# Idle products out, a stacked 128-row spread, and a sooner wait in a two-layer transformer kernel

**Profile.** One profiled execution on the slowest core, in us unless ns is written; L12 is line 12 of the kernel. 1 busy time (PEld: TensorE's weight loads), 2 busy tenths in 40 slices (PEclk: granted clock), 3 DMA queues, 4 the chain that ended last, 5 costly groups with the idle time before them and its releaser, 6 DMA issues.

```text
span 146.6 us, 4594 instructions; the slowest of 8 cores (145.4 to 146.6 us)
## 1 busy us (share of the span) xinstructions
PE 123.8 (84%) x1623; PEld 82.5 (56%) x1623; DVE 82.8 (56%) x214; ACT 85.3 (58%) x180; POOL 47.0 (32%) x79
## 2 busy tenths in 40 slices
PE   5996688888676499999998999998977799999980
PEld 5573554647524467365553344433345599999970
DVE  1668878692377862647684677772144643333363
ACT  4066699781453661753688777789417905444450
POOL 7250767476992028296222211311001000000000
PEclk9999999999568557999999999999999999999998
DMA  3870999142000002004167910000000000000001
GB/s 110 198 175 10 258 223 259 16 64 49 5 0 4 4 2 65 0 6 125 36 166 238 338 76 0 4 0 0 4 0 2 0 0 7 0 0 0 0 4 38
DMA packets 8848, 9.13 MB, mean 62 GB/s; under 512 B 4762, under 2 KB 7450, under 8 KB 8314
## 3 DMA queue, kind: packets, MB, share of 16 engines
q1 hardware_dynamic: 8682, 8.77, 22.7%
q10 hardware_dynamic: 144, 0.06, 0.2%
HBM read 7.85 MB, written 0.98 MB: 60 GB/s over the span
## 4 chain that ended last, share of the span: by engine, by line
PE 60%; ACT 16%; DVE 12%; issue 9%; DVEq 1%; ACTq 0%
PE ps L998 9%; PE ps L981 7%; PE ps L827 6%; PE ps L812 5%; PE ps L785 5%; PE ps L550 5%; PE ps L587 3%; PE ps L871 2%; ACT probs L1223 2%; ACT ex L1114 2%; PE ps L733 2%; PE ps L849 2%; PE ps L685 2%; PE ps L700 1%; ACT M L1060 1%
## 5 line engine op out<-in xcount | busy, mean ns | idle before, releaser
L1530 DVE TENSOR_REDUCE neg_max<-ps 128x2 f32<-128x1024 f32 x16 | 19.3, 1223 | 7.1 <-PE ps L785 7.1
L1223 ACT ACTIVATE probs<-ps 128x512 f32<-128x512 f32 x32 | 18.4, 596 | 3.8 <-PE ps L812 3.0
L1251 ACT ACTIVATE Z<-ps,late_sb 128x256 f32<-128x256 f32 x32 | 13.3, 471 | 12.5 <-PE ps L981 12.3
L998 PE MATMUL ps<-w_sb,Z 128*128 128x128 f32 x128 | 15.5, 276 | 1.1 <-ACT Z L1251 1.1
L998 PEld LDWEIGHTS ps<-w_sb,Z 128*128 128x128 f32 x128 | 15.3, 192 | 1.7 <-issue 1.4
L981 PE MATMUL ps<-M,w_sb 128*128 128x256 f32 x64 | 15.0, 381 | 0.0
L1619 DVE SCALAR_TENSOR_TENSOR sq<-ps,weight,sq 128x128 f32<-128x128 f32 x16 | 5.6, 351 | 15.1 <-PE ps L998 15.1
L550 PE MATMUL ps<-idle 128*128 128x512 bf16 x41 | 13.8, 472 | 0.0
L812 PE MATMUL ps<-Qs,states 128*128 128x256 bf16 x64 | 11.8, 274 | 0.9 <-ACT Qs L1211 0.3
L981 PEld LDWEIGHTS ps<-M,w_sb 128*128 128x128 f32 x64 | 11.6, 190 | 1.3
L827 PE MATMUL ps<-probs,Qblk 128*32 128x256 f32 x128 | 10.0, 389 | 0.0
(11 more groups left out here) (222 smaller groups left out, 244.6 us busy)
## 6 DMA issues: line engine op xcount, KB each, us to landing
w_sb<-w SPq DMA_DIRECT2D x4, 1024.0 KB, 10.9
states<-k_scratch SPq DMA_DIRECT2D x2, 288.0 KB
b_sb<-b SPq DMA_DIRECT2D x1, 512.0 KB, 4.8
k_scratch<-U SPq DMA_DIRECT2D x3, 128.0 KB
late_sb<-late SPq DMA_DIRECT2D x1, 347.0 KB, 6.5
Qs<-q_scratch SPq DMA_DIRECT2D x2, 144.0 KB
xT_sb<-xT SPq DMA_DIRECT2D x1, 256.0 KB, 3.0
x<-x_rows SPq DMA_DIRECT2D x1, 256.0 KB, 3.8
```

The source lines that it names most:

```text
L998: mm = nc.tensor.matmul(ps[:, down_banks(x)[q], 0:P], hidden[:, x % 2, f, q * P:(q + 1) * P], w2[:, x, f, :], start=f == 0, stop=f == FF_B ...
L1223: nc.scalar.activation(probs[:, g % 2, k, j:j + 2, :].rearrange("p j t -> p (j t)"), ps[:, TILE_BANKS[k % 2], :], ACT.Exp).then_inc(s_prob ...
L1251: nc.scalar.activation(hidden[:, x % 2, f, :], ps[:, bank, c:c + OWN], ACT.Gelu_apprx_tanh, bias=late[:, n:n + 1]).then_inc(s_gelu, 1)
L1530: nc.vector.tensor_reduce(neg_max[:, p % 2, j * NQ:(j + 1) * NQ], ps[:, 2 * (u % 2):2 * (u % 2) + 2, :], AX, ALU.max, negate=True).then_in ...
```

**Starting point.**

| | before |
|---|---|
| median of 3 runs | 149.95 us (148.42 to 587.86) |
| the profiled execution | 148.17 us |
| its span on the slowest core | 146.6 us |
| TensorE busy | 123.8 us (84%), 1623 products |
| ScalarE, VectorE, GpSimd busy | 85.3, 82.8, 47.0 us |
| idle products (`warm`, L550) | 41, 13.8 us busy |
| share of the chain that ended last: TensorE, ScalarE, VectorE, issue | 60%, 16%, 12%, 9% |

**Reference program.**

```python
def layer_norm(x, w, b, eps=1e-05):
    mu = jnp.mean(x, axis=-1, keepdims=True)
    var = jnp.mean(jnp.square(x - mu), axis=-1, keepdims=True)
    return (x - mu) * lax.rsqrt(var + eps) * w + b

def attention(x, w_qkv, b_qkv, w_o, b_o):          # 16 heads, dh = 8
    q, k, v = jnp.split(x @ w_qkv + b_qkv, 3, axis=-1)
    ...
    scores = jnp.einsum('bqhd,bkhd->bhqk', q, k) / jnp.sqrt(dh)
    probs = jax.nn.softmax(scores, axis=-1)
    ctx = jnp.einsum('bhqk,bkhd->bqhd', probs, v).reshape(B, T, D)
    return ctx @ w_o + b_o

def moe_ff(x, w_gate, w1, b1, w2, b2):             # 8 experts, top 2
    probs = jax.nn.softmax(t @ w_gate, axis=-1)
    tw, ti = lax.top_k(probs, TOP_K)
    tw = tw / jnp.sum(tw, axis=-1, keepdims=True)
    for e in range(N_EXPERTS):
        we = jnp.sum(jnp.where(ti == e, tw, 0.0), axis=-1)
        out = out + we[:, None] * (jax.nn.gelu(t @ w1[e] + b1[e]) @ w2[e] + b2[e])

x = _layernorm(x + layer0(x))                      # the states and the first attention
h = x + attention(layer_norm(x, ln1_w, ln1_b), w_qkv, b_qkv, w_o, b_o)
x = _layernorm(x + h + moe_ff(layer_norm(h, ln2_w, ln2_b), w_gate, w1, b1, w2, b2))
```

**Modification.** From the first layer norm on, all `warm` calls have 0 products: 25 of the 41. The high and the middle part of 64 key channels now stand in the two halves of 128 rows, so that a head is spread by two products (high and middle together, then low) where there were three. Only units 0 and 1 are spread so. The rows of units 2 and 3 come from a projection of their own (512 columns, keys in the lower 64 rows, queries in the upper), are copied by ScalarE, and are split by GpSimd in four instructions over 128x512 elements, before GpSimd's splits of the maxima. The three pairs of stores now hold units 2 and 3 alone. GpSimd's `x1` and `h` move behind its third split of maxima. The first `down` waits for an earlier step of the expert weights.

```diff
-        WARM = (5, 0, 6, 0, 3, 2, 7, 0, 6, 7, 2, 2, 1, 2)
+        WARM = (5, 0, 6, 0, 3, 2, 0, 0, 0, 0, 0, 2, 0, 0)
...
-            for g in range(SPREAD):
-                r = slice(MD * HPU * g, MD * HPU * (g + 1))
-                sp.dma_start(row_of[r, g, :], a["row_of"]).then_inc(d_spread, 16)
...
+            for half, g in product(range(STACKED), range(SPREAD)):
+                at = HALF * half + MD * HPU * g
+                sp.dma_start(row_of[at:at + MD * HPU, g, :], a["row_of"][half]).then_inc(d_spread, 16)
+
+            for n in range(PARTS):
+                sp.wait_ge(s_parts_kq, n + 1)
+                sp.dma_start(k_scratch[SPREAD:, n].rearrange("g d j t -> g (d j) t"), parts_kq[0:HALF, n, :]).then_inc(s_k_stored, 16)
+                sp.dma_start(q_scratch[SPREAD:, :, n].rearrange("g d j t -> (g d) j t"),
+                             parts_kq[HALF:P, n, 0:OWN]).then_inc(s_q_stored, 16)
...
-            pool.wait_ge(s_rstd1, 1)
-            for q in range(NQ):
-                ins = nc.gpsimd.tensor_scalar(x1[:, q, :], y0[:, q, :], moments[:, q, 0:1], rstd[:, q:q + 1], ALU.subtract,
-                                              ALU.mult)
-            then(ins)
-            nc.gpsimd.tensor_tensor(h[:], x1[:], l("bias_o").unsqueeze(1).to_broadcast([P, NQ, E]),
-                                    ALU.add).then_inc(s_hbase, 1)
+            pool.wait_ge(s_kq, 1)
+            nc.gpsimd.tensor_tensor(parts_kq[:, 0, :], rows_kq[:], ones[:].to_broadcast([P, S]), ALU.mult).then_inc(s_parts_kq, 1)
+            pool.wait_ge(s_parts_kq, 1)
+            then(nc.gpsimd.tensor_tensor(rest_kq[:], rows_kq[:], parts_kq[:, 0, :], ALU.subtract))
+            nc.gpsimd.tensor_tensor(parts_kq[:, 1, :], rest_kq[:], ones[:].to_broadcast([P, S]), ALU.mult).then_inc(s_parts_kq, 1)
+            pool.wait_ge(s_parts_kq, 2)
+            nc.gpsimd.tensor_tensor(parts_kq[:, 2, :], rest_kq[:], parts_kq[:, 1, :], ALU.subtract).then_inc(s_parts_kq, 1)
...
             for p in range(PAIRS):
                 split_max(p)
+                if p == 2:
+                    base()
...
             nc.tensor.matmul(ps[:, 7, 0:OWN], w_qkv2[:, 0:E], xnT[:, 0:OWN], start=True, stop=True).then_inc(s_q_ps, 1)
+            nc.tensor.matmul(ps[:, KQ_BANK, :], w_qkv2[:, 3 * E:], xnT[:], start=True, stop=True).then_inc(s_k_ps, 1)
...
+                if u == 0:
+                    pe.wait_ge(s_kq, 1)
...
+            def spread(out, g, kind, j, n, stack, low):
+
+                if n == HIGH:
+                    return nc.tensor.matmul(out, row_of_b[:, g, kind, j, HIGH, :], stack, start=True, stop=False)
+                return nc.tensor.matmul(out, row_of_b[:, g, kind, j, LOW, :], low, start=False, stop=True)
...
-                for n in range(PARTS):
-                    mm = nc.tensor.matmul(ps[0:K_ROWS, bank, :], row_of_b[:, 1, 0, j, n, :], parts_k[:, n, :],
-                                          start=n == 0, stop=n == PARTS - 1)
+                for n in (HIGH, LOW):
+                    mm = spread(ps[0:K_ROWS, bank, :], 1, 0, j, n, stack_k[:], low_k[:])
...
-                    pe.wait_ge(s_weight, 1)
+                    pe.wait_ge(s_tilt, 1)
...
             act.wait_ge(s_rest_k, 1)
-            nc.scalar.activation(parts_k[:, 1, :], rest_k[:], ACT.Copy).then_inc(s_mid_k, 1)
+            nc.scalar.activation(stack_k[HALF:P], rest_k[HALF:P], ACT.Copy).then_inc(s_mid_k, 1)
+            act.wait_ge(s_k_ps, 2)
+            nc.scalar.activation(rows_kq[:], ps[:, KQ_BANK, :], ACT.Identity, bias=l("bias_kq2")).then_inc(s_kq, 1)
...
-            remainder(rest_q[:], ps[:, 7, 0:OWN], bias_q2[:], parts_q[:, 0, :])
-            remainder(parts_q[:, 1, :], ps[:, 7, 0:OWN], bias_q2[:], parts_q[:, 0, :]).then_inc(s_mid_q, 1)
+            then(remainder(rest_q[:], ps[:, 7, 0:OWN], bias_q2[:], stack_q[:]))
+            remainder(stack_q[low], ps[low, 7, 0:OWN], bias_q2[low], stack_q[low]).then_inc(s_mid_q, 1)
...
-            then(nc.vector.tensor_tensor(left[:], left[:], wide(best[:]), ALU.mult))
+            nc.vector.tensor_tensor(left[:], left[:], wide(best[:]), ALU.mult).then_inc(s_tilt, 1)
+            dve.wait_ge(s_tilt, 1)
```

More of the change, by code:

```diff
@@ L52 @@
 PARTS = 3
+STACKED = 2
 K_ROWS = PARTS * PARTS * MD
@@ L131, in two_layers @@
         ident_b, idle = sb("ident_b", [P, P], BF16), sb("idle", [P, 512], BF16)
-        w_qkv2, w_o = sb("w_qkv2_sb", [P, 3 * E]), sb("w_o_sb", [P, E])
+        w_qkv2, w_o = sb("w_qkv2_sb", [P, 4 * E]), sb("w_o_sb", [P, E])
         w1, w2 = sb("w1_sb", [P, N_EXP, FF]), sb("w2_sb", [P, N_EXP, FF_BLK, E])
@@ L172, in two_layers @@
         Vblk = sb("Vblk", [P, NT, ROWS_Y, QD, COLS_X])
-        (row_of,) = within(Vblk, (SPREAD, HPU * PARTS * K_ROWS))
-        (row_of_b,) = within(Vblk, (SPREAD, 2, HPU, PARTS, K_ROWS), dt=BF16)
+        (row_of,) = within(Vblk, (SPREAD, HPU * STACKED * K_ROWS))
+        (row_of_b,) = within(Vblk, (SPREAD, 2, HPU, STACKED, K_ROWS), dt=BF16)
         Qblk = sb("Qblk", [P, QH, NT, P])
@@ L189, in two_layers @@
         bias_q2 = sb("bias_q2", [P, 1])
-        parts_q, parts_k = within(U3, (PARTS, OWN), (PARTS, S), dt=BF16)
+        stack_q, low_q, stack_k, low_k, parts_kq = within(U3, (OWN,), (OWN,), (S,), (S,), (PARTS, S), dt=BF16)
+        rows_kq, rest_kq = within(ex, (S,), (S,))
         Qs = sb("Qs", [P, UNITS, HPU, OWN], BF16)
@@ L211, in two_layers @@
         d_spread = sem("d_spread")
-        d_b2 = sem("d_b2")
         s_vst = [sem(f"s_vst{k}") for k in range(2)]
@@ L231, in two_layers @@
         s_y0, s_stats, s_var1, s_rstd1, s_rstd2, s_xn, s_ln = sems("s_y0 s_stats s_var1 s_rstd1 s_rstd2 s_xn s_ln")
[L232 to L235, removed]
+        (s_xnT_ps, s_xnT, s_const2, s_k_ps, s_q_ps, s_v2_ps, s_hi_k, s_hi_q, s_mid_k, s_lo_k, s_mid_q, s_lo_q,
+         s_k_stored, s_q_stored, s_clear, s_v2) = sems(
+            """s_xnT_ps s_xnT s_const2 s_k_ps s_q_ps s_v2_ps s_hi_k s_hi_q s_mid_k s_lo_k s_mid_q s_lo_q
+            s_k_stored s_q_stored s_clear s_v2""")
         s_load = {g: sem(f"s_load_{g}") for g in range(SPREAD, UNITS)}
-        s_keys_ps, s_keys, s_queries_ps, s_queries, s_queries_late, s_rest_k = sems(
-            "s_keys_ps s_keys s_queries_ps s_queries s_queries_late s_rest_k")
+        s_keys_ps, s_keys, s_queries_ps, s_queries, s_queries_late, s_rest_k, s_kq, s_parts_kq = sems(
+            "s_keys_ps s_keys s_queries_ps s_queries s_queries_late s_rest_k s_kq s_parts_kq")
         s_keys1_ps, s_keys1, s_queries1_ps, s_queries1 = sems("s_keys1_ps s_keys1 s_queries1_ps s_queries1")
@@ L243, in two_layers @@
             s_hbase s_h""")
-        (s_var3, s_std3, s_hn, s_hT_ps, s_hT, s_gate, s_gmax, s_gexp, s_weight, s_accbase, s_bias, s_up, s_gelu,
+        (s_var3, s_std3, s_hn, s_hT_ps, s_hT, s_gate, s_gmax, s_gexp, s_tilt, s_weight, s_accbase, s_bias, s_up, s_gelu,
          s_down, s_acc, s_var4, s_std4, s_result, s_out) = sems(
-            """s_var3 s_std3 s_hn s_hT_ps s_hT s_gate s_gmax s_gexp s_weight s_accbase s_bias s_up s_gelu
+            """s_var3 s_std3 s_hn s_hT_ps s_hT s_gate s_gmax s_gexp s_tilt s_weight s_accbase s_bias s_up s_gelu
             s_down s_acc s_var4 s_std4 s_result s_out""")
@@ L319, in down_banks @@
             return DOWN_BANKS[x % 2]
-        TILE_BANKS, MAX_BANK, CTX_BANK = (4, 5), 7, 6
+        TILE_BANKS, MAX_BANK, CTX_BANK, KQ_BANK = (4, 5), 7, 6, 1
         CTXT_BANKS, H_BANKS, HT_BANKS, IDLE_BANK = (0, 2), (1, 3), (7, 5), 4
         FETCH_PAD = 72
-        WARM = (5, 0, 6, 0, 3, 2, 7, 0, 6, 7, 2, 2, 1, 2)
+        WARM = (5, 0, 6, 0, 3, 2, 0, 0, 0, 0, 0, 2, 0, 0)
         def turns_of(g):
@@ L375, in _ @@
             sp.wait_ge(s_r, 1)
-            sp.dma_start(b2[:], a["b2"].unsqueeze(0).to_broadcast([P, N_EXP, E])).then_inc(d_b2, 16)
+            sp.dma_start(b2[:], a["b2"].unsqueeze(0).to_broadcast([P, N_EXP, E])).then_inc(d_w2[1], 16)
             experts(0)
@@ L506, in _ @@
             pool.wait_ge(d_weights, 6 * 16)
-            nc.gpsimd.tensor_scalar(w_qkv2[:, 0:E], w_qkv2[:, 0:E], MD ** -0.5, None, ALU.mult).then_inc(s_q_scaled, 1)
-            nc.gpsimd.tensor_scalar(bias_q2[:], l("bias_q2"), MD ** -0.5, None, ALU.mult).then_inc(s_q_scaled, 1)
-            nc.gpsimd.tensor_scalar(ident_b[:], ident[:], 1.0, None, ALU.mult).then_inc(s_identb, 1)
+            nc.gpsimd.tensor_scalar(w_qkv2[:, 0:E], w_qkv2[:, 0:E], MD ** -0.5, None, ALU.mult).then_inc(s_const2, 1)
+            nc.gpsimd.tensor_scalar(bias_q2[:], l("bias_q2"), MD ** -0.5, None, ALU.mult).then_inc(s_const2, 1)
+            nc.gpsimd.tensor_scalar(w_qkv2[:, 4 * E - HALF:], w_qkv2[:, 4 * E - HALF:], MD ** -0.5, None, ALU.mult).then_inc(s_const2, 1)
+            pool.wait_ge(s_const2, 3)
+            nc.gpsimd.tensor_scalar(l("bias_kq2")[HALF:P], l("bias_kq2")[HALF:P], MD ** -0.5, None, ALU.mult).then_inc(s_const2, 1)
+            pool.wait_ge(s_const2, 4)
+            nc.gpsimd.tensor_scalar(ident_b[:], ident[:], 1.0, None, ALU.mult).then_inc(s_const2, 1)
```

(85 more changed lines are left out.)

19 lines of the change are left out of this document (3 added, 16 removed).

**Forecast.** Bounds: the chain of splits behind the projections, TensorE and ScalarE by turns up to 80 us, then TensorE alone. Gains of 1.6 us against a likeliest clock loss of 1.2 us; predicted 149.3 us, range 146.8 to 152.4 us.

**Effect.** Run time went up by 1.7%.

The changed kernel took 151.8 us (median of 6 runs, 151.13 to 152.51), the kernel before 149.45 us beside it (6 runs, 148.04 to 149.95, and one of 587.86); the ratio is 1.0168, with a 95% interval of 1.0127 to 1.021. A ratio leaves out executions in which a whole die lagged at a lower clock: of the changed kernel's six, 151.63 and 152.51 us. The kernel became slower, where the prediction had it very slightly faster. On another chip the same pair later gave 1.0085 (1.0051 to 1.0119), so the size of the loss differed between the two chips, and the sign did not.

A forecast was written before the change was run, and what follows sets the result against it.

The forecast's parts named there:

- 1.6 us of gains: Sum of the predicted gains: 0.1 us at the first norm, 0.9 us in the late spreads, 0.6 us at the first down-projection.
- a fall of TensorE's clock: Without idle products, float32 projections or up-projections take twice as long: 0.5 to 3 us each, likeliest loss 1.2 us in all.
- the spread's gain: Fewer TensorE products in the spread: 0.9 us of gain, in the late spreads at 76 to 80 us.
- the two light stretches: 59 to 60 and 108 to 111 us, TensorE little used; a clock fall there slows projections and up-projections respectively.
- TensorE's 2.6 us fewer: Eight key and eight query spreads lose 2.6 us of TensorE's work, little of it on the path.
- its first split of the maxima: On GpSimd, at 71.69 us before the change; predicted to start some 0.6 us late, behind the four new splits.
- the four splits: GpSimd's four splits of 128x512: an estimated 5.8 us, from about 66.4 to 72.3 us.
- The sooner wait: The first down-projection waits for a step ending at 116.56 us where the old one ended at 117.13: 0.6 us gained.
- free 0.1 us at the first norm: Seven idle products from 58.60 us end at 60.27, just as the first normed row arrives; omitting them frees about 0.1 us.

**Why the prediction was wrong.**

The prediction saw both sides of the change and added them up to 0.4 us faster: 1.6 us of gains against 1.2 us for a fall of TensorE's clock. (The 149.3 us that it gave is 0.65 us under the 149.95 us known then, not 0.4.) The kernel came out 1.7% slower by the ratio, 2.35 us by the medians. The measured time lay inside the stated range, but about 1.2 us of it, an estimate, came from a dip of the clock that the prediction does not name; the direction was wrong.

**The main cause: TensorE at half clock in the first up-projections of the experts.** With the idle products left out, TensorE was lightly used from the end of the attention through the second norm (on core 0 busy 2.50 us of 4, then 0.33 of 2). The granted clock fell to 0.50 on all eight cores, and the 16 float32 up-projections behind it took 5.15 to 6.45 us where there had been 3.69. Putting only the idle products back into the changed kernel took its ratio to the kernel before from 1.0085 to 0.9957 on one chip, which is 1.9 us. Leaving only them out of the kernel before put 1.4 to 1.6 us on the path of every core. By ratios, the 2.5 us (1.0168) of the result are about 1.9 us for the missing idle products, less 0.6 us for the rest of the change, and an estimated 1.2 us for the dip that is told below.

**The steps that failed: the size of the clock's loss, and the size of the spread's gain.** The prediction named the mechanism, the two light stretches and what would run at half clock, and then took 1.2 us as the likeliest loss; it measured 1.9 us. The spread was to give 0.9 us; it measured about 0.3 us, and all gains together 0.6 us where 1.6 us were said. A loss larger by 0.7 us and gains smaller by 1.0 us lead from the 0.4 us faster of the forecast to the 1.3 us slower (ratio 1.0085) of the chip without the dip; either miss by itself turns the sign.

The clock's loss was taken as if the fall were a matter of chance. In the tail it was not: in three profiles without the idle products, all 24 cores fell behind the attention, the last of them within the first 0.5 us of the ups. The profile of the kernel before had shown such a fall already, to half clock by 47 us, behind a wait of TensorE at 43 to 45 us. At half clock throughout, 3.69 us of ups would be an estimated 7.4 us; 5.15 to 6.51 us were measured on the 24 cores, as the clock came back before their end. Of the kernel before's own time, 1.1 us had been a wait for the expert weights that the slower ups then covered: the first down began 4.76 us after the first up in the kernel before, and 6.29 us on core 0 of the changed one. A further 0.3 us lies in the gate and the transposes ahead. Behind the first norm the fall came on some cores only: 15 of the same 24 show it.

**A loss that it did not foresee: the dip to 0.81 in the experts.** In the profiled execution of the result, all cores ran at 0.81 from about 124 us, one die until 130 or 131, the other until 139 us; the first die dipped again between 140 and 143 us, to the end. Core 4 took 23.67 us from the first down to the last 32 where 21.15 are usual, 2.5 us more; core 0 lost 1.2 us there and another 0.7 in the last downs. On the other chip a profile of the changed kernel had no such dip, and its ratio was 1.0085 in place of 1.0168. If the two chips are otherwise alike, about half of the measured slowdown goes with the dip. It was also seen on two cores of a version with the tail's idle products in. On the first chip the kernel before took 148.0 to 149.95 us and its one profile has no dip; why it would strike only the changed kernel there stays open. That it belongs to chip and execution and not to this change is not shown: on a third chip the kernel before had lagging cores in all seven runs, and with its idle products left out in none of four, while on the second chip only the changed kernel lagged, in two of nine.

**The gains: 1.6 us said, 0.6 us measured** (ratio 0.9957 to the kernel before, with all idle products in).
- The spread was said to give 0.9 us in its late part. From the last projection of layer 1 to the last contexts the kernel before takes 46.1 us on every core. With the idle products in, the changed kernel took 45.40 to 46.33 us on the cores of two profiles, with medians of 45.9 and 45.7, a gain of 0.2 to 0.4 us. Without them it gained 0.75 us on core 0, whose clock held, and next to nothing on cores that fell behind the first norm (45.99 to 46.72 us in the profile of the result). That TensorE's 2.6 us fewer would mostly not be on the path was right.
- The new 512-column projection ahead of the spread was put at nothing. It took TensorE 0.86 us. On a core whose clock held it was hidden, and the first spread product came 8.30 us after the start of the last projection of layer 1, 8.25 us before. With the idle products in it came after 8.83 to 9.10 us.
- GpSimd was said to be late with its first split of the maxima. It was not: the four splits took 4.8 us where 5.8 were estimated, and the split of the maxima began at 71.55 us, 71.69 before, so the 0.6 us were not there. From the timeline of the changed kernel:

```profile
71.55 0.23 POOL L541 TENSOR_SCALAR max_parts<-neg_max 128x4 bf16<-128x4 f32 x1 [0.17 <-DVE neg_max L1546]
```

- The sooner wait was said to give 0.6 us. With the idle products in, the stage from the first up to the first down went from 4.76 to 4.20 us, 0.56: right. In the changed kernel itself nothing of it arrived, since the ups had become the last to end.
- The idle products were said to free 0.1 us at the first norm. With the tail's alone put back, the time did not differ from all put back (ratios 0.9685 and 0.9664 on one chip). That is right in effect, though by two things that cancel: the first score product came 0.2 us sooner on a core whose clock held, and 0.2 to 0.5 us later on one whose clock fell.
- Some 0.3 us more went nowhere: a gap on VectorE that left the second norm turned up again at the end (below).

The windows of core 4 in the profile of the result show the dip begin under full load, 1 us each:

```profile
123.00:124.00 1.00, 1.00 (x6) 0.90 (x5) 0.51 (x2) 0.57 (x2) 0.00 (x0) 1.00 0.00 0
124.00:125.00 1.00, 1.00 (x9) 0.97 (x9) 0.00 (x0) 0.98 (x3) 0.00 (x0) 0.84 0.00 0
125.00:126.00 1.00, 1.00 (x9) 1.00 (x9) 0.35 (x1) 0.13 (x1) 0.00 (x0) 0.81 0.00 0
...
138.00:139.00 1.00, 1.00 (x9) 1.00 (x9) 0.35 (x1) 0.00 (x0) 0.00 (x0) 0.81 0.00 0
139.00:140.00 1.00, 1.00 (x6) 0.88 (x5) 0.78 (x3) 0.00 (x0) 0.00 (x0) 0.95 0.00 0
```

The Trainium skill, page "TensorE: Matmul & The Clock Gate", section "Part 1: The HAM clock gate (the "warmup" mystery)", has two states, 1.2 GHz after idling and 2.4 GHz when busy. The traces agree: 0.50 behind the light stretch, 1.00 with it filled. The same section of the Trainium skill names a third state, a peak-current limit of 13/16 of the clock, once three cores of a die run dense products; it holds while the load lasts and takes the whole die. The value agrees, 0.81 in these rows. The rest agrees in part only: the dip ended at 130 to 131 or at 139 us with TensorE still wholly busy; in one profile two cores of a die showed it and two showed 1.00; and the kernel before ran dense float32 products on all eight cores for over 20 us at 1.00 in both of its profiles. That the dip is this limiter is argued from the value, and not shown.

**What to carry to other kernels.**

An idle product ahead of float32 work is not waste to be cleared: look at how long TensorE would be light without it and at what runs right behind. If such a stretch elsewhere in the same trace was followed by half clock, expect the fall. Where the time is that of the slowest of eight cores, one core that falls is enough, so price it in full even where some cores escape. The price is the doubled work behind it, less what comes after the clock's return and less what another wait hides. A gain that shortens a wait is worth nothing once another engine ends later, so check the two changes of one diff against each other. And compare versions on the same chip, with each core's clock beside each time: here one unchanged kernel took 148 us on one chip and 153 on another.

**What the runs showed of the hardware.**

- The granted clock was at times 0.81 under full load, in stretches of 6 to over 30 us. TensorE's products were slower with it: 98 against 84 products in 14 us, and one expert's ups and downs took 4.24 us where they take 3.51 at 1.00. Cores of one die differed in it in the same execution.
- VectorE has a gap of about 0.3 us whose place differs between the two programs. In the kernel before, the first statistics of the second norm and their aggregation have 0.46 us between them, in both of its profiles and in the one with its idle products left out. From its timeline on the last chip (start, us, engine, line, operation, [idle before <- what ended it]):

```profile
107.52 0.30 DVE L1569 BATCH_NORM_STATS2 stats<-ps 128x6 f32<-128x128 f32 x1 [0.58 <-PE ps L959]
108.27 0.18 DVE L1570 BATCH_NORM_AGGREGATE moments<-stats 128x2 f32<-128x6 f32 x1 [0.46 <-DVE stats L1569]
```

In the timeline of the changed kernel with all idle products back, on the same chip, they have 0.15 us between them, and the gap stands in the final norm instead:

```profile
107.31 0.18 DVE L1586 BATCH_NORM_AGGREGATE moments<-stats 128x2 f32<-128x6 f32 x1 [0.15 <-DVE stats L1585]
...
140.31 0.35 DVE L1636 SCALAR_TENSOR_TENSOR sq<-ps,weight,sq 128x128 f32<-128x128 f32 x1 [0.34 <-issue]
```

The trace names no cause ("issue"), and none was tested. It makes the stage of the second norm 0.3 us shorter (8.57 against 8.88 us) and the way from the last 32 downs to the end 0.3 us longer (8.47 against 8.15 us on core 0), so a stage's gain has to be checked against the end of the kernel.
